# The fp32 recurrent state between ScalarE and VectorE: an SBUF tile in place of a PSUM bank

## The diff under test

`state` becomes an SBUF tile of 128x2 fp32; the PSUM tensor of 128x512 fp32, a bank of which only two columns were used, is gone. ScalarE writes the tile in L315 and VectorE reads it in L422; waits, order and arithmetic stay.

```diff
+        state = sb("state", [D, B])
...
         pre = ps("pre", [128, 2, 512])
-        state = ps("state", [128, 256, B])
         mask = ps("mask", [128, E, N])
...
-                nc.scalar.activation(state[:, 0, :], columns(pre, q, s), ACT.Tanh, scale=1 / UP).then_inc(s_ready, 1)
+                nc.scalar.activation(state[:, :], columns(pre, q, s), ACT.Tanh, scale=1 / UP).then_inc(s_ready, 1)
...
-                low_part(columns(lo, q, s), state[:, 0, :], columns(hi, q, s), 0).then_inc(lo_ready, 1)
+                low_part(columns(lo, q, s), state[:, :], columns(hi, q, s), 0).then_inc(lo_ready, 1)
```

## What the kernel has to compute

```
xp = einsum('bld,de->ble', x, Wx)                  # x: (2, 512, 128)
h  = tanh(xp[:, t] + h @ Wh)                       # t = 0..511, one after the other; hs holds every h
onehot = one_hot(argmax(hs @ Wr + br), 8)
g  = gelu(einsum('bsd,edh->bseh', hs, W1) + b1)    # 8 experts, 128 -> 384, exact gelu
y  = einsum('bseh,ehd->bsed', g, W2) + b2          # 384 -> 128
out = x + einsum('bsed,bse->bsd', y, onehot)
```

## Baseline

| | |
|---|---|
| median of 3 runs | 370.12 us (369.42 to 370.16) |
| profiled execution | 370.02 us, its span 368.2 us |
| granted TensorE clock | 1.0 |
| PE busy | 339.3 us (92%) |
| ACT busy | 212.7 us (58%) |
| DVE busy | 186.2 us (51%) |
| chain that ended last | PE 87%, ACT 5%, DVE 5%, issue 1%, DMA 1% |
| L315 starts, two neighbours in the first chunk | 8.74 and 9.39 us |
| L322, mean of one (page) | 179 ns |
| waits of ACT L322 for PE early L605 | 128.0 us in 421 waits |

### Profiler output for the unedited kernel

One profiled execution on the slowest core, in us unless ns is written; L12 is line 12 of the kernel. 1 busy time (PEld: TensorE's weight loads), 2 busy tenths in 40 slices (PEclk: granted clock), 3 DMA queues, 4 the chain that ended last, 5 costly groups with the idle time before them and its releaser, 6 DMA issues.

```text
span 368.2 us, 17485 instructions
## 1 busy us (share of the span) xinstructions
PE 339.3 (92%) x7020; PEld 316.2 (86%) x7020; DVE 186.2 (51%) x1453; ACT 212.7 (58%) x1728; POOL 28.9 (8%) x51
## 2 busy tenths in 40 slices
PE   3753799999999999999999999999999999999976
PEld 2542698999989898999989899998989899998975
DVE  3798554545455454545445454545445454544542
ACT  3973666656565565656556565656566665656520
POOL 5259400000000000000000000000000000000000
PEclk9999999999999999999999999999999999999999
DMA  6940000000000000000000000000000000000000
GB/s 193 252 64 2 2 3 8 3 4 6 4 5 4 6 4 6 4 2 8 3 7 3 8 2 4 6 4 6 4 6 4 5 5 2 7 5 5 4 6 6
DMA packets 7587, 6.28 MB, mean 17 GB/s; under 512 B 3360, under 2 KB 6738, under 8 KB 7506
## 3 DMA queue, kind: packets, MB, share of 16 engines
q1 hardware_dynamic: 4178, 4.31, 4.3%
q0 software_dynamic: 3184, 0.79, 2.4%
q10 hardware_dynamic: 144, 0.07, 0.1%
HBM read 5.43 MB, written 0.52 MB: 16 GB/s over the span
## 4 chain that ended last, share of the span: by engine, by line
PE 87%; ACT 5%; DVE 5%; issue 1%; DMA 1%
PE z L632 18%; PE y L642 17%; PE pre L594 13%; PE early L604 9%; PE z L635 6%; PE y L645 6%; PE early L601 4%; PE early L605 4%; PE pre L589 3%; PE mask L663 3%; ACT hi L322 2%; DVE W_part L501 2%; PE y L582 1%; PE y L649 1%; PE z L657 1%
## 5 line engine op out<-in xcount | busy, mean ns | idle before, releaser
L322 ACT ACTIVATE hi<-early 128x2 f16<-128x2 f32 x511 | 91.4, 179 | 131.7 <-PE early L605 128.0
L422 DVE CUSTOM_DVE_ANT_0 lo<-state,hi 128x2 f16<-128x2 f32 x512 | 85.2, 166 | 159.4 <-ACT state L315 139.4
L594 PE MATMUL pre<-hi,Wh_part 128*128 128x2 f16 x1533 | 112.5, 166 | 0.0
L601 PE MATMUL early<-xp,ident_up 128*128 128x2 f16 x511 | 97.4, 191 | 10.2 <-ACT hi L322 8.5
L604 PE MATMUL early<-head,Wh_part 128*128 128x2 f16 x510 | 92.3, 181 | 0.0
L642 PE MATMUL y<-gm_hi,W_part 128*128 128x64 f16 x1152 | 90.6, 235 | 0.0
L632 PE MATMUL z<-hm_hi,W_part 128*128 128x64 f16 x1152 | 89.2, 238 | 1.1 <-DVE hm_hi L458 1.1
L594 PE MATMUL pre<-lo,Wh 128*128 128x2 f16 x511 | 84.9, 166 | 5.3 <-DVE extreme L422 5.3
L317 ACT ACTIVATE head<-pre 128x2 f16<-128x2 f32 x511 | 86.4, 169 | 0.0
L315 ACT ACTIVATE state<-pre 128x2 f32<-128x2 f32 x512 | 80.8, 158 | 7.4 <-PE pre L594 5.2
L601 PEld LDWEIGHTS early<-xp,ident_up 128*128 128x128 bf16 x511 | 63.7, 125 | 24.3 <-ACT hi L322 15.2
(11 more groups left out here) (95 smaller groups left out, 339.6 us busy)
## 6 DMA issues: line engine op xcount, KB each, us to landing
W_sb<-in_L_ffn_W_dram SPq DMA_DIRECT2D x1, 1536.0 KB, 7.4
W_part<-in_L_ffn_W_dram POOLq DMA_DIRECT2D x1, 768.0 KB, 17.8
out_dram<-y_sb SPq DMA_DIRECT2D x16, 32.0 KB
x_sb<-in_x_dram SPq DMA_DIRECT2D x2, 240.0 KB, 7.6
Wh_sb<-in_L_cond_Wh_dram ACTq DMA_DIRECT2D x1, 64.0 KB, 2.0
Wx_sb<-in_L_cond_Wx_dram SPq DMA_DIRECT2D x1, 64.0 KB, 2.5
b_sb<-in_L_ffn_b_dram SPq DMA_DIRECT2D x3, 12.0 KB
b_sb<-in_L_ffn_b_dram SPq DMA_DIRECT2D x3, 4.0 KB
```

Source lines behind the costliest of these rows:

```text
L322: nc.scalar.activation(columns(hi, q, s), early[:, 0, :], ACT.Tanh, scale=1 / UP).then_inc(e_ready, 1)
L422: return nc.vector.tensor_tensor_reduce(out=out, in0=v, in1=v_hi, scale=UP, scalar=0.0, op0=ALU.subtract, op1=ALU.max, accum_out=extreme[: ...
L594: return nc.tensor.matmul(columns(pre, q, s), part, state_part, start=False, stop=True, skip_group_check=True)
L601: nc.tensor.matmul(early[:, 0, :], ident_up[:, :], columns(xp16, q, s), start=True, stop=False)
```

## Measured

The kernel now needs 2.3% more time.

The kernel after takes 378.14 us (median of 4 runs, 377.69 to 378.59), the kernel before 369.90 us (median of 4 runs, 369.42 to 370.16). The ratio is 1.0227, with a 95% interval from 1.0211 to 1.0242: the medians are 8.2 us apart.

A forecast was written before the change was run, and what follows sets the result against it. The recurrence through the head was taken to bound the kernel; the way through `lo` grows 5 to 18 ns, beyond about 9 ns slack 3 to 4 ns a step, over 511 steps about 1.8 us: 372.0 us, range 369.3 to 376.0.

The forecast's parts named there:

- The recurrence bounds the kernel, and the change touches only the way through `lo`: Each step, L315 to L315, 0.65 us: the way through the head binds; the change lengthens only L315, split, `lo` wait, last matmul.
- ScalarE's write to SBUF adds 11 to 21 ns: L315 takes 158 ns to PSUM; like instructions to SBUF take 169 and 179 ns, so 11 to 21 ns are added.
- VectorE, reading SBUF only, gives 3 to 6 ns back: VectorE's split L422, both inputs in SBUF: some 163 ns against 166, so about 3 to 6 ns come back.
- The way through `lo` has a slack of about 9 ns: The way through VectorE's split is only a little shorter than that through the head: 0 to 15 ns, about 9 taken.
- No work is added or removed elsewhere: Outside L315's write and VectorE's split the change was taken to add or remove no work.
- The strongest way to the other side: If the PSUM write delays L317 behind L315, the head way loses up to 15 ns a step: about 365 us; faster 0.11.

## Looking back

### Why the prediction was wrong

The kernel became 8.2 us slower (378.14 against 369.90 us, ratio 1.0227, 1.0211 to 1.0242), where 1.8 us more had been forecast, with 376.0 as the upper bound. **Main cause:** ScalarE's fp32 write takes 172 ns into SBUF and 157 ns into PSUM, and it lies on the way L315, VectorE's split, TensorE's wait for `lo`, last matmul, L315, which had only about 2 to 4 ns to spare. The mean step grew from 0.6557 to 0.6666 us, 10.9 ns, over 512 steps 5.6 us; an ordinary step, 29 of every 32, grew by 13 ns, from 0.647 to 0.660 us. With the write moved to SBUF and VectorE reading a constant in PSUM, the step was 0.6663 us; with the write left in PSUM and VectorE reading a constant in SBUF, 0.6560 us. A **second cause** adds about 3.5 us: VectorE's split now reads two SBUF operands and is held while GpSimd splits W2.

Point by point:

- *The recurrence bounds the kernel, and the change touches only the way through `lo`.* Right. With the write alone moved, TensorE's work was the same and the step still grew, to 0.6663 us. With the last matmul taking `lo` of two steps back, the kernels with `state` in SBUF and in PSUM had the same step, 0.7125 and 0.7122 us: the write matters only through the wait for `lo`.
- *ScalarE's write to SBUF adds 11 to 21 ns.* Right in size: 15 ns, 157 to 172. The Trainium skill says the same in direction, in "ScalarE: Activation LUTs", section "Step-by-step: what each stage is for": of an activation's destinations, PSUM is the one with the lower latency. The trace agrees with the direction, by 15 ns.
- *VectorE, reading SBUF only, gives 3 to 6 ns back.* Wrong: the usual split went from 167 to 169 ns. The estimate took a 128x64 split and subtracted about 1 ns for each of 62 elements, a price that no row shows; a few ns can't be had that way.
- *The way through `lo` has a slack of about 9 ns.* Mis-sized. With the write alone in SBUF this way grew by 15 ns and the ordinary step by 13 (0.647 to 0.659 or 0.660 us); with the split's own 2 ns it grew by 17, and the step again by 13. So the slack was 2 to 4 ns. Read from timeline rows of 10 ns resolution, 0 to 15 ns was as good as could be said. These two terms together turned 10.9 ns a step into 3 or 4. The middle values, 11.5 ns of growth less 9 of slack, would even leave only 2.5 ns, or 1.3 us, where the sum says 1.8.
- *No work is added or removed elsewhere.* This is the step that left out the second cause. No work was added, but a wait was. The split that starts at 22.60 us takes 1.94 us and ends with GpSimd's instruction, at 24.54 and 24.52 us, where before a split ran in 0.15 us beside such an instruction. TensorE's idle time until `lo` went from 5.7 to 12.5 us. With the read alone in SBUF it was 12.4 us, and the kernel took 373.69 us against 369.27; with the write alone it was 5.9 us, and 373.74 us. Without GpSimd's split of W2 the kernels with SBUF and PSUM state took 366.34 and 360.49 us, 5.85 us apart. By total times the second cause is thus 2.4 us from this pair and 4.4 from the kernel with the read alone. The profiles put it closer: from the first to the last start of ScalarE's fp32 write it is 8.9 us that the change adds, 5.4 without GpSimd's work, and 3.8 with the read alone, so the stalls are 3.5 to 3.8 us. The time behind the last start varied between 14.8 and 16.0 us, with `state` in either memory; that is why the causes add up to more than 8.2 us. What sets that time is not shown. This was in the trace before, too: L501, a VectorE instruction with two SBUF inputs that takes 0.55 us elsewhere, took 2.23 and 2.53 us while GpSimd split W2, and no split of the state took over 0.17 us:

```profile
29.22 2.53 DVE L501 TENSOR_TENSOR W_part<-W_rest,W_part 128x384 bf16<-128x384 f32 x1
```

- The Trainium skill has the rule for that, in "SBUF — State Buffer", section "Who interferes with whom": a VectorE instruction with two SBUF inputs contends with a GpSimd instruction that reads SBUF, and one with at most one SBUF input does not, outside the 2-port modes. The traces agree for this split: 0.15 us with one SBUF input, 1.94 us with two.
- *The strongest way to the other side: L317 starts sooner and the kernel takes 365 us.* It did not happen: L317 starts 0.07 us behind L315 in both kernels.

### What to carry to other kernels

A small tile that one engine hands to the next inside a recurrence is part of the loop: choose its memory by the writer's and the reader's durations, and take 10 or 15 ns a step times the number of steps as a real cost when two ways round the loop are nearly level. Count the SBUF inputs of every VectorE instruction that runs while GpSimd works on SBUF; an input in PSUM kept the split in this loop free of a stall of its own of up to 2.2 us, though it still stood in line behind other VectorE instructions that were held (5.7 us of TensorE's waits before, 12.5 after). When a mean of steps is read, look whether all of them are of one kind: 10.9 ns in the mean was 13 ns in the ordinary step. A whole PSUM bank spent on two columns can be worth it for both reasons.

### What the runs showed that was not expected

A wait whose event had come 0.3 us ago was, as it seems, not free on ScalarE. In the two kernels whose last matmul takes `lo` of two steps back, one more wait stands ahead of the fp32 write. It put the write 0.17 us behind the instruction before it instead of 0.11 to 0.12, and the kernels took 399 and 401 us; with `state` in PSUM the mean step was 0.7122 us, 57 ns over the 0.6557 of before. The wait was not tried by itself, so its share is argued from the timeline. TensorE's wait for VectorE's split, in front of the last load of L594, makes an ordinary step 13 ns longer and shows in no idle column of the profile, because the loads of TensorE are recorded as overlapping; it was seen only in start-to-start times. And GpSimd's nine instructions, on no path that the list of waits names, cost the kernel before 8.8 us (369.27 to 360.49 us). With them left out, VectorE's L546 took 0.76 us in place of 2.42 and L501 never more than 0.55 us in place of 2.53, and TensorE's loads waited 0.2 us for the split of the state in place of 5.7.
